# A four-layer block on one core: one block for an attention's preparation and loop, and half-row score products

**Trace summary.** One profiled execution on the slowest core, in us unless ns is written; L12 is line 12 of the kernel. 1 busy time (PEld: TensorE's weight loads), 2 busy tenths in 40 slices (PEclk: granted clock), 3 DMA queues, 4 the chain that ended last, 5 costly groups with the idle time before them and its releaser, 6 DMA issues. The chain is left out here.

```text
span 916.4 us, 15913 instructions
## 1 busy us (share of the span) xinstructions
PE 770.3 (84%) x5742; PEld 367.3 (40%) x5759; DVE 594.5 (65%) x1206; ACT 517.2 (56%) x1137; POOL 170.7 (19%) x261
## 2 busy tenths in 40 slices
PE   1799999988944699998863799999999999999653
PEld 0455656554412477775430123232332323332421
DVE  4546565643356333364976889898988989981386
ACT  1634444433443244454430388888888888889464
POOL 4012221220014710604641001010101001001010
PEclk9989999999966699999885599999999999999858
DMA  9600000000020312211222110101010111000001
GB/s 307 201 2 1 1 1 1 1 1 1 0 86 30 118 54 85 71 33 36 84 102 108 71 62 3 78 20 77 25 69 32 58 42 47 3 1 2 1 1 46
DMA packets 32028, 44.99 MB, mean 49 GB/s; under 512 B 3488, under 2 KB 26656, under 8 KB 30032
## 3 DMA queue, kind: packets, MB, share of 16 engines
q1 hardware_dynamic: 29248, 37.75, 11.9%
q0 software_dynamic: 2560, 4.41, 1.8%
q10 hardware_dynamic: 144, 1.81, 0.6%
HBM read 31.43 MB, written 12.32 MB: 48 GB/s over the span
## 5 line engine op out<-in xcount | busy, mean ns | idle before, releaser
L1853 DVE TENSOR_REDUCE sa_NM<-ps 128x1 f32<-128x1024 f32 x256 | 300.8, 1216 | 48.7 <-PE ps L1735 46.3
L1815 ACT ACTIVATE sa_PR<-ps 128x512 f32<-128x512 f32 x512 | 270.3, 599 | 49.9 <-PE ps L1753 47.9
L1753 PE MATMUL ps<-sa_QS,sa_KS 75*32 75x512 bf16 x2048 | 159.1, 387 | 9.6 <-DMA sa_QS<-sa_MT 7.2
L1764 PE MATMUL ps<-sa_PR,sa_VG 128*32 128x512 f32 x1024 | 133.5, 597 | 0.3 <-ACT sa_PR L1815 0.2
L1734 PE MATMUL ps<-sa_KS,sa_QS 64*128 64x512 bf16 x256 | 94.6, 408 | 25.9 <-DMA sa_KH<-parts_k 12.8
L1735 PE MATMUL ps<-sa_KH,sa_QH 64*128 64x512 bf16 x256 | 94.6, 408 | 0.0
L1753 PEld LDWEIGHTS ps<-sa_QS,sa_KS 75*32 75x32 bf16 x2048 | 43.8, 95 | 111.5 <-ACT sa_PR L1815 61.7
L1734 PEld LDWEIGHTS ps<-sa_KS,sa_QS 64*128 64x128 bf16 x256 | 22.2, 94 | 121.4 <-issue 66.1
L1304 DVE TENSOR_TENSOR ex_h<-ex_sg,ps 128x352 f32<-128x352 f32 x46 | 23.8, 518 | 67.2 <-ACT ex_sg L1172 62.7
L344 PE MATMUL ps<-WA,ATT 128*128 128x128 f32 x48 | 15.2, 431 | 38.7 <-ACT ATT L300 31.5
L1685 POOL CAST sa_MP<-sa_NM 128x16 bf16<-128x16 f32 x16 | 3.1, 196 | 232.5 <-DVE sa_NM L1853 232.5
(11 more groups left out here) (289 smaller groups left out, 1287.5 us busy)
## 6 DMA issues: line engine op xcount, KB each, us to landing
sa_QS<-parts_q SPq DMA_DIRECT2D x24, 192.0 KB
sa_KS<-parts_k SPq DMA_DIRECT2D x24, 192.0 KB
sa_QH<-parts_q SPq DMA_DIRECT2D x16, 192.0 KB
sorted_x<-zeros SPq DMA_DIRECT2D x2, 1472.0 KB, 11.5
sorted_y<-ex_ys SPq DMA_DIRECT2D x46, 64.0 KB
WE<-pack_b SPq DMA_DIRECT2D x2, 1408.0 KB, 8.3
WC<-pack_c SPq DMA_DIRECT2D x1, 1924.5 KB, 7.1
WA<-pack_a ACTq DMA_DIRECT2D x1, 1766.0 KB, 7.4
```

What stands on the lines that cost most here:

```text
L1753: ins = pe.matmul(ps[32 * c:32 * (c + 1), bank(n), :], KS[0:KR, g % NQ, kc // 4, h, k:k + 32], QS[0:KR, g % NQ, u % 2, h, :], start=True, ...
L1764: ins = pe.matmul(ps[32 * h:32 * (h + 1), PV, :], VG[:, (u // 2) % 2, kc, h, :], PR[:, kc % 2, h, :], start=(kc == 0), stop=(kc == KC - 1) ...
L1815: act.activation(PR[:, kc % 2, h, :], ps[:, bank(n), :], ACT.Exp, scale=SCALE).then_inc(ring_used, 1)
L1853: dve.tensor_reduce(NM[:, v % 2, x:x + 1], ps[:, 2 * (t % 2):2 * (t % 2) + 2, :].rearrange("p b n -> p (b n)"), AX.X, ALU.max, negate=True ...
```

**Timings so far.**

| | before |
|---|---|
| median of 3 runs (lowest to highest) | 918.06 us (916.19 to 918.76) |
| profiled execution: its time / its span | 918.26 us / 916.4 us |
| PE busy | 770.3 us (84%) |
| DVE busy | 594.5 us (65%) |
| ACT busy | 517.2 us (56%) |
| POOL busy | 170.7 us (19%) |
| first layer's score products (L643) | 68 records, 29.1 us |
| second attention's row scores (L1734, L1735) | 256 records each, 94.6 us each |
| its row maxima (L1853) | 256 records, 300.8 us |

**Task.**

```python
# stage 1: sliding window attention over 64 memory rows + tokens, 4 heads of 32
q, k, v = heads(x_in @ wq.T), heads(x_in @ wk.T), heads(x_in @ wv.T)
mask = (j <= i) & (j > i - 64)
logits = jnp.where(mask, einsum('bhqd,bhkd->bhqk', q, k) / sqrt(32), NEG)
out = softmax(logits) @ v @ wo.T
# ... then one gradient step of a small MLP on these rows, and a gated sum

# stage 3: full attention, 16 heads of 8, after stage 2 (8 experts, 2 chosen per token)
query = heads(ct_q @ Wu_q + b) + heads(rope(ct_q @ Wq_r + b, cos, sin))
key   = heads(ct_kv @ Wu_k + b) + heads(rope(x @ Wk_r + b, cos, sin))
out = softmax(query @ key.T / scale) @ value @ Wo + b
# stage 4: a channel mix
```

**Change tried.** In the first layer KM holds two copies of the keys instead of four, masked for the even and for the odd heads (`alternate`, the sum of two head masks, made by GpSimd). The score product k takes rows 64k to 64k+63 of QT and KM, the two heads that live there; both score products come ahead of both mask products. ScalarE and VectorE write one copy each, and VectorE no longer waits for the second of ScalarE's. In the second attention the preparation's per-engine code becomes functions that run at the head of the loop's block, so the engines don't meet in between; its buffers and the loop's share one `arena`, and TensorE, GpSimd and SyncE get waits of their own.

```diff
-            KM = sbi("KM", [P, NH0, PADC])
+            KM = sbi("KM", [P, 2, PADC])
+            alternate = sbi("alternate", [P, 2])
...
+                    pool.tensor_tensor(alternate[:, :], w("headmask")[:, 0:2], w("headmask")[:, 2:4], ALU.add).then_inc(cast, 1)
...
-                        dve.wait_ge(k_out, 2 * (j + 1))
-                        for h in (2, 3):
-                            dve.tensor_scalar(KM[:, h, NB * j:NB * j + n], ps[:, 4 + j % 2, 0:n],
-                                              w("headmask")[:, h:h + 1], None, ALU.mult).then_inc(k_out_dve, 1)
+                        dve.wait_ge(k_out, j + 1)
+                        dve.tensor_scalar(KM[:, 1, NB * j:NB * j + n], ps[:, 4 + j % 2, 0:n],
+                                          alternate[:, 1:2], None, ALU.mult).then_inc(k_out_dve, 1)
...
-                        for h in (0, 1):
-                            act.activation(KM[:, h, NB * j:NB * j + n], ps[:, 4 + j % 2, 0:n], ACT.Copy,
-                                           scale=w("headmask")[:, h:h + 1]).then_inc(k_out, 1)
+                        if j == 0:
+                            act.wait_ge(cast, 1)
+                        act.activation(KM[:, 0, NB * j:NB * j + n], ps[:, 4 + j % 2, 0:n], ACT.Copy,
+                                       scale=alternate[:, 0:1]).then_inc(k_out, 1)
...
                             for k in range(2):
-                                dst = ps[:, SB[k], 0:2 * KW]
-                                pe.matmul(dst, QT[:, NPM + P * t:NPM + P * (t + 1)],
-                                          KM[:, 2 * k:2 * k + 2, P * t:P * t + KW], start=True, stop=False)
-                                ins = pe.matmul(dst, idb[:, :], masks[:, m, :, :], start=False, stop=True)
+                                rows = slice(P // 2 * k, P // 2 * (k + 1))
+                                pe.matmul(ps[:, SB[k], 0:2 * KW], QT[rows, NPM + P * t:NPM + P * (t + 1)],
+                                          KM[rows, :, P * t:P * t + KW], start=True, stop=False)
+                            for k in range(2):
+                                ins = pe.matmul(ps[:, SB[k], 0:2 * KW], idb[:, :], masks[:, m, :, :], start=False, stop=True)
...
-            with nc.Block() as block:
-                @block.gpsimd
-                def _(pool):
...
+        arena = sb("arena", [P, 12 * NB])
...
         with nc.Block() as block:
             @block.sync
             def _(sp):
+                prepare_sync(sp)
+                sp.wait_ge(rows_set, 1 + NQ)
                 stack(sp, 1)
...
             def _(pool):
+                prepare_gpsimd(pool)
+                pool.wait_ge(v_read, 4 * NJ)
...
-                parts_landed(pool)
                 for n in range(2):
                     pool.memset(VG[:, n, :, :, :], 0.0).then_inc(zeroed, 1)
...
             def _(pe):
+                prepare_tensor(pe)
+                pe.wait_ge(ct_ready, NJ)
+                pe.wait_ge(q_read, NJ)
...
                 for t, v, u, s in steps():
+                    if v == 0:
+                        pe.wait_ge(k_read, NJ)
+                    if u == s == 0:
+                        pe.wait_ge(v_read, 4 * NJ)
...
             def _(act):
+                prepare_scalar(act)
...
             def _(dve):
+                prepare_vector(dve)
```

More of the change, by code:

```diff
@@ L473, in _ @@
                     casts = Count(cast)
-                    casts.n = 4
-                    pool.wait_ge(cast, 4)
+                    casts.n = 5
+                    pool.wait_ge(cast, 5)
                     b1 = w("b1row")
@@ L519, in _ @@
                             statistics(k + 2)
-                    dve.wait_ge(loaded_a, 48)
+                    dve.wait_ge(cast, 1)
                     for j in range(5):
@@ L592, in qk_of @@
                             pe.wait_ge(q_out, j - 1)
-                            pe.wait_ge(k_out, 2 * (j - 1))
-                            pe.wait_ge(k_out_dve, 2 * (j - 1))
+                            pe.wait_ge(k_out, j - 1)
+                            pe.wait_ge(k_out_dve, j - 1)
                         pe.matmul(ps[:, 2 + j % 2, 0:n], w("wqT"), XT[:, NB * j:NB * j + n], start=True, stop=True).then_inc(qk_ready, 1)
@@ L632, in _ @@
                 def _(pe):
-                    pe.wait_ge(cast, 4)
+                    pe.wait_ge(cast, 5)
                     for s in range(T0 + 2):
@@ L1408, in parts_landed @@
                 eng.wait_ge(parts_out[n], 16 * 12)
[L1410 to L1423, removed]
-            with nc.Block() as block:
-                @block.gpsimd
-                def _(pool):
[L1428 to L1515, removed]
-                        act.wait_ge(ct_psum, j + 1)
-                        wait(act, v_psum, j - 1)
-                        act.activation(CT[:, j % 2, :], ps[:, 0, :], ACT.Identity, bias=w("b_down")).then_inc(ct_ready, 1)
-                    def first(u):
-                        act.wait_ge(qk_ready, u + 1)
-                        act.activation(SPL[:, (u // 2) % 2, u % 2, 0, :], qk[:, u % 2, :], ACT.Copy).then_inc(first_part, 1)
-                    def second(u):
-                        act.wait_ge(rest_ready, u + 1)
-                        act.activation(SPL[:, (u // 2) % 2, u % 2, 1, :], rest[:, u % 2, :], ACT.Copy).then_inc(second_part, 1)
-                    for j in range(2):
-                        n1.xnt_of(act, j, XNT)
-                        compressed(j)
[L1531 to L1535, removed]
-                        second(2 * j)
-                        if j >= 2:
-                            first(2 * j + 1)
-                        second(2 * j + 1)
-                        act.wait_ge(v_psum, j + 1)
-                        act.wait_ge(rows_set, 1)
-                        b, kc = j // 2, 4 * (j % 2)
-                        for n in range(4):
-                            ins = act.activation(VA[:, 4 * b:4 * b + 4, kc + n, :, 0:DH1],
-                                                 ps[:, 7, P * n:P * (n + 1)].rearrange("p (g h d) -> p g h d", h=4, d=DH1), ACT.Copy)
-                            ins.then_inc(v_read, 1)
-                        if j < 2:
-                            n1.deviation_y(act, j + 2)
-                            n1.deviation_x(act, j + 2)
-                            n1.xnt_of(act, j + 2, XNT)
-                            compressed(j + 2)
-                    act.wait_ge(v_read, 4 * NJ)
-                @block.vector
-                def _(dve):
-                    chain = Count(dve_done)
-                    def normalised(j):
-                        chosen.combine(dve, chain, j, chosen.after, Y, n1.y_stat)
-                        n1.factors_y(dve, j)
-                        n1.sum_x(dve, j)
-                        n1.factors_x(dve, j)
-                        n1.xn_by_vector(dve, j)
-                    def rests(j):
-                        for u in (2 * j, 2 * j + 1):
-                            dve.wait_ge(first_part, u + 1)
-                            wait(dve, split, u - 1)
-                            dve.tensor_tensor(rest[:, u % 2, :], qk[:, u % 2, :], SPL[:, j % 2, u % 2, 0, :],
-                                              ALU.subtract).then_inc(rest_ready, 1)
-                        for u in (2 * j, 2 * j + 1):
-                            dve.wait_ge(second_part, u + 1)
-                            dve.tensor_tensor(SPL[:, j % 2, u % 2, 2, :], rest[:, u % 2, :], SPL[:, j % 2, u % 2, 1, :],
-                                              ALU.subtract).then_inc(split, 1)
-                    for j in range(NJ):
-                        pos = slice(NB * (j % 2), NB * (j % 2 + 1))
-                        cos, sin = w("cos")[:, pos], w("sin")[:, pos]
-                        for k, (bank, psum, read, bs) in enumerate((((1, 2, 3), q_psum, q_read, ("b_uq", "b_qr", "b_qr_sw")),
-                                                                    ((4, 5, 6), k_psum, k_read, ("b_uk", "b_kr", "b_kr_sw")))):
-                            u = 2 * j + k
-                            dve.wait_ge(psum, 3 * j + 1)
-                            wait(dve, qk_ready, u)
-                            chain.add(dve.scalar_tensor_tensor(out=r1[:, :], in0=ps[:, bank[1], :], scalar=w(bs[1]), in1=cos,
-                                                               op0=ALU.add, op1=ALU.mult))
-                            dve.wait_ge(psum, 3 * j + 2)
-                            n = chain.add(dve.scalar_tensor_tensor(out=r2[:, :], in0=ps[:, bank[2], :], scalar=w(bs[2]), in1=sin,
-                                                                   op0=ALU.add, op1=ALU.mult))
-                            dve.wait_ge(dve_done, n - 1)
-                            dve.wait_ge(psum, 3 * j + 3)
-                            dve.scalar_tensor_tensor(out=r3[:, :], in0=ps[:, bank[0], :], scalar=w(bs[0]), in1=r1[:, :],
-                                                     op0=ALU.add, op1=ALU.add).then_inc(read, 1)
```

(206 more changed lines are left out.)

**Estimate beforehand.** A serial chain was taken to bound the first layer's loop; 10 us from its score products, 1.3 us from preparation and 2 us from the joined block sum to 13.3 us, so 904.8 us, between 893 and 911.5.

**Effect.** Change in run time: -0.48%.

The changed kernel takes 913.73 us in the median of 20 runs (909.56 to 920.77), against 918.67 us before (915.67 to 926.04). The ratio is 0.9952, with a 95% interval of 0.9934 to 0.9970: some 4.4 us faster, where 13.3 us were forecast.

A forecast was written before the change was run, and what follows sets the result against it.

The forecast's parts named there:

- The half-row score products: First layer's loop: two score products side by side save 0.6 us for each of 17 tiles, 10 us; 5.4 us if half overlapped.
- the joined block: Way into the second attention's loop: 2 us of TensorE's 12.79 us idle time saved, since neither load nor store moves.
- the first layer's scores lie on a serial chain: First layer's loop: scores, hidden row, tanh, transposes, error and back product follow serially, so all the saving is on it.
- two float32 products of 64 rows can run side by side: First layer's loop: float32 products on separate parts of the array overlap, so a tile pays about 0.96 us, not 1.60.
- this saves 0.6 us a tile: First layer's loop: scores and masks fall from 1.60 to about 0.96 us a tile, taken as 0.6 us for 17 tiles.
- a pass of half the rows for as long as one of all rows: First layer's loop: a tile's score passes were counted at 0.64 us, plus 0.32 us for the masks.
- The small products on 32 columns: Evidence for overlap: eight passes of the small products at 158.34 all fit into 0.42 us, far less than end to end.
- The preparation of the first layer: Ahead of the first layer's loop: half as many key copies, TensorE's 0.85 us wait for one; 1.3 us saved.
- the wait ahead of the row scores: Second attention: TensorE's 12.79 us idle ahead of the first row scores is for the load of the stacked keys.
- the joined block could only gain: Second attention: 2 us gained, 10 or more at the forecast's low end, nothing at its high end.
- The feared loss: First layer's loop: lower granted clock adds over 1 us a tile, about 925 us; chance of a slower kernel 0.04.

**Why the prediction was wrong.**

The main cause of the outcome lies in two terms of the sum. The half-row score products, counted at 10 us, gave 0.33 us a tile or 5.6 us; and the joined block, counted at 2 us, cost about 2.5 us. The first layer's part alone made the kernel 7.5 us faster (911.12 us, ratio 0.9918), the joined block alone 2.5 us slower (1.0027, interval 1.0004 to 1.0050), and both together 4.4 us faster. With the block at nothing, the loop's 5.6 us and the 2.4 us of the first layer's preparation would have made 910 us, close to those 911.12 us: the term with the wrong sign is the block's.

**That the first layer's scores lie on a serial chain, and that two float32 products of 64 rows can run side by side, was right.** The passes start two by two, and with the two products set apart again the kernel took 935.69 us, some 20 us more.

**That this saves 0.6 us a tile was the mis-sized term.** It is 0.33 us, 5.6 us for 17 tiles instead of 10 us. The sum took a pass of half the rows for as long as one of all rows, 0.32 us, and put the change between full and half rows at nothing. In the trace it is 0.42 us from each half-row pass to the next start, and the first pass starts 0.53 us behind the last pass of the product before it, not 0.43 us: three times 0.10 us a tile, of the 0.64 us that were to be saved. A weight load that is not hidden can account for the first half-row pass, whose load starts with it (126.09). It does not for the second, whose load had ended 0.13 us before the pass (126.20 and 0.19 us, against 126.52). Whether a half-row pass costs 0.42 us anywhere, or only beside a change of rows, is not shown, for a tile has only two in a row. The small products on 32 columns that stood as evidence showed overlap, and not what a pass costs once the array is divided. The Trainium skill (TensorEngine Tiling (Array Packing), Key Properties) says that a change of tiling mode drains the engine; the 0.10 us ahead of the first half-row pass agree with that. The Trainium skill (TensorE: Matmul & The Clock Gate, Part 3, The mechanism) lists weight loads as overlapping running products only where their rows differ; the traces do not agree, for full-row loads of 0.19 us were hidden behind passes on the same rows, and so were the loads of the second half-row passes.

**The preparation of the first layer,** counted at 1.3 us, gave 2.4 us in the pair of profiles (39.1 to 36.7): besides the wait of 0.85 us for VectorE's last key copy, three of the four other blocks of queries start earlier as well. In a second execution of the changed kernel it gave 1.3 us (37.8), so part of the 2.4 us is luck of that execution.

**That the wait ahead of the row scores is for the load and not for the other engines was right.** TensorE idled 12.79 us before and 12.95 us after, with no meeting left; three more loads of 192 KB ahead of the load lengthened it to 19.90 us. The 2 us counted for the joined block were not there at all: with the joined block alone the row scores began at 489.14 us, against 489.35 us before.

**That the joined block could only gain was the step that failed.** The prediction counted 2 us for it, and nothing at worst, because neither the load nor the stores move; what it would do to the loop behind the first row scores stood at nothing, without a reason. From the first to the last row scores the loop took 336.3 and 336.5 us in the two traces with separate blocks and 337.0 to 341.2 us in the six with a joined one. TensorE waited 8.2 to 9.3 us for the loaded maxima instead of 7.2 and 7.6 us. In three of the six traces its granted clock also fell behind such a wait, of 1.94 to 3.06 us; over the 4 us behind one of 1.94 us it was 0.57, and twelve products of the key scores took 1.47 us instead of 0.83 us. The length of the wait is not all that counts, for behind another of 1.94 us and one of 2.19 us the clock stayed at 1.00. Why the maxima land later in the joined block stays open: holding back the second set of stacked loads until the first had landed left the time at 914.86 us.

**A loss that neither half showed stands beside these.** Executions of the whole change had a median granted clock of 0.909 and 0.907, against 0.912 before and 0.911 and 0.912 for the halves. In the one traced at 915.51 us, near the median, the way from the first layer to the row scores took 287.8 us, against 283.9 us before, with a clock of 0.91 against 0.96 in its first 40 us. Whether the change brings this about is not shown.

**The feared loss, that the emptier array lets the clock fall in the first layer's loop, did not come.** There the granted clock was 0.98 before and after, over 40 to 200 us; with the two half-row products set apart it was 0.95.

**What to carry to other kernels.**

Two products of half the rows side by side do not cost one product's time: count what a trace shows for the change between full and divided rows, here three times 0.10 us a tile, before multiplying by the tiles. Before taking out a meeting of engines, read what the first instruction behind it waits for; if it is a load, only a faster or earlier load helps. Where a loop has waits of a microsecond or two for loads, longer ones can cost a stretch of lower clock in one execution and none in another, so a change that only shifts loads is to be timed by itself, and one trace of it is not enough.

**What the runs showed of the hardware.**

Behind the first row scores the stacked loads ran at 75 GB/s and filled 19% of the 16 DMA engines, that is three of them. This is the DMA view of the kernel after for that stretch, 480 to 500 us (queue, kind, packets, MB, share of 16 engines):

```profile
DMA packets 300, 1.51 MB, mean 75 GB/s; under 512 B 33, under 2 KB 120, under 8 KB 134
...
q1 hardware_dynamic: 300, 1.51, 19.0%
```

The Trainium skill (DMA: Bandwidth & Descriptors, Why a DMA increments its semaphore by 16 and not by 1) says that a DMA is spread over the largest number of engines, up to 16, that divides the slowest dimension of both its sides; most of these have three parts on one side and 24 rows on the other, which gives three, and the 19% agree. Whether loads shaped for more engines land earlier was not tried. A float32 pass over 384 columns took 0.32 us to the next start on all 128 rows, and 0.42 us on 64 rows where only two such passes follow one another between full-row products. And executions of one kernel differ by their clock in code that the change does not touch: between the first layer and the row scores two executions of the changed kernel took 281.9 and 287.8 us, with a granted clock of 1.00 and 0.91 in the first 40 us of it.
